# Dividing attention probabilities by their sums before the transposition, in a decoder of twelve stages

## What was changed

Each unit's probabilities are multiplied by the reciprocals of their row sums in place, in SBUF, before TensorE transposes them: two multiplications of 128x512 per batch on VectorE, with the reciprocal broadcast along the 128 keys of each head. The transposition now waits for this. The repetition of the reciprocals, their transposition (`divisors`), the copy of the turned reciprocals and the multiplication of the product (`divided`) are gone. ScalarE copies the product with the values from its bank to `oT` in the place of the copy of the turned reciprocals. Sum and reciprocal are computed in unit u itself when u is odd, not two units later (lag 3 becomes none).

```diff
--- before.py
+++ after.py
@@ -2581,11 +2581,11 @@
     U, PROJECTIONS = 2 * G, 2 * CH + G
     (ctx_in_even, ctx_in_odd, mask_in, xn_ready, xnT_psum, xnT_ready, projected, even_ready, odd_ready, named, order_psum,
      bias_ready, floor_steps, s_psum, raw_max, max_ready, shift_ready, e_ready, p_ready, t_psum, pt_ready, av_psum,
-     r_steps, sum_ready, rrep_ready, rT_psum, rT_ready, oT_ready, y_psum, x_part) = p.plan(
+     r_steps, sum_ready, normal_ready, oT_ready, y_psum, x_part) = p.plan(
         ctx_in_even=8, ctx_in_odd=8, mask_in=16, xn_ready=G, xnT_psum=1, xnT_ready=1, projection_psum=PROJECTIONS,
         even_projections_ready=PROJECTIONS // 2, odd_projections_ready=PROJECTIONS // 2, mask_named=1, mask_order_psum=1,
         mask_ready=1, floor_steps=4, s_psum=U, raw_max=U, max_ready=U, masked_shift_ready=G, masked_exp_ready=G, p_ready=U,
-        t_psum=U, pt_ready=U, av_psum=G, reciprocal_steps=G, masked_sum_steps=G, rrep_ready=G, rT_psum=G, rT_ready=G, oT_ready=G,
+        t_psum=U, pt_ready=U, av_psum=G, reciprocal_steps=G, masked_sum_steps=G, normalised=U, oT_ready=G,
         y_psum=G, expert_added=G)
     prep, = p.plan(stage_prepared=0)
     S_BANK, T_BANK, F_BANK, O_BANK, M_BANK = p.bank[0:2], p.bank[2:4], p.bank[4:6], p.bank[6], p.bank[7]
@@ -2600,7 +2600,7 @@
         probs, probsT = t("probs", [128, 4, CH * S]), t("probsT", [128, 4, CH * S])
         nmax, rsum, rrec, rowmax, eshift, e = (t(k, [128, G, HEADS]) for k in ("nmax", "rsum", "rrec", "rowmax", "eshift", "e"))
         pads, nfloor = t("pads", [128, 2, G]), t("nfloor", [128, 2, G])
-        rrep, rT, oT = t("rrep", [128, 2, HEADS * HD3]), t("rT", [128, CH * S]), t("oT", [128, CH * S])
+        oT = t("oT", [128, CH * S])
 
         def prepare(pool):
 
@@ -2687,7 +2687,7 @@
                                 done.then_inc(s_psum.sem, 1)
 
                 def transposes(g, u, first):
-                    pe.wait_ge(*p_ready.at(g, u + 1))
+                    pe.wait_ge(*normal_ready.at(g, u + 1))
                     if not (first and u < 2):
                         pe.wait_ge(*pt_ready.at(g, u - 1))
                     for ch in range(CH):
@@ -2709,16 +2709,10 @@
                                       tile_position=(0, 64 * r), skip_group_check=True)
                     last.then_inc(av_psum.sem, 1)
 
-                def divisors(g, b, first):
-                    pe.wait_ge(*rrep_ready.at(g, b + 1))
+                def output(g, b, first):
+                    pe.wait_ge(*oT_ready.at(g, b + 1))
                     if not (first and b == 0):
                         pe.wait_ge(*x_part.at(g, b))
-                    for ch in range(CH):
-                        last = nc.tensor.transpose(M_BANK[:, batch(ch)], rrep[:, b % 2, batch(ch)], p.ident[:])
-                    last.then_inc(rT_psum.sem, 1)
-
-                def output(g, b):
-                    pe.wait_ge(*oT_ready.at(g, b + 1))
                     for ch in range(CH):
                         last = mm(M_BANK[:, 0:D], lhsT=oT[:, batch(ch)], rhs=w["L3_xattn_Wout"][:, ch, :],
                                   start=(ch == 0), stop=(ch == CH - 1))
@@ -2738,11 +2732,10 @@
                             transposes(h, hu, first)
                         if u % 2 == 0 and not (first and u < 4) and (steps or u < 4):
                             h, ha, hu = before(g, a, u, 4, U)
-                            divisors(h, hu // 2, first)
                             values(h, ha, hu // 2, first)
                         if u % 2 == 1 and not (first and u < 5) and (steps or u < 5):
                             h, _, hu = before(g, a, u, 5, U)
-                            output(h, hu // 2)
+                            output(h, hu // 2, first)
                 all_groups(pe, units, U)
 
             @block.scalar
@@ -2765,10 +2758,10 @@
                     for u in range(steps or AFTER):
                         if u % 2 == 1 and not (first and u < 5) and (steps or u < 5):
                             h, _, hu = before(g, a, u, 5, U)
-                            act.wait_ge(*rT_psum.at(h, hu // 2 + 1))
+                            act.wait_ge(*av_psum.at(h, hu // 2 + 1))
                             if not (first and u == 5):
-                                act.wait_ge(*oT_ready.at(h, hu // 2))
-                            nc.scalar.activation(rT[:], M_BANK[:], ACT.Copy).then_inc(rT_ready.sem, 1)
+                                act.wait_ge(*y_psum.at(h, hu // 2))
+                            nc.scalar.activation(oT[:], O_BANK[:], ACT.Copy).then_inc(oT_ready.sem, 1)
                         if steps:
                             b, r = u // 2, u % 2
                             act.wait_ge(*max_ready.at(g, u + 1))
@@ -2830,23 +2823,17 @@
                         dve.wait_ge(*av_psum.at(g, u // 2 - 1))
                     v.tensor_copy(probsT[:, u % 4, :], T_BANK[u % 2][:]).then_inc(pt_ready.sem, 1)
 
-                def reciprocals(g, a, b, first):
+                def normal(g, a, b):
                     dve.wait_ge(*e_ready.at(g, b + 1))
                     v.scalar_tensor_tensor(rsum[:, b, :], e[:, b, :], pads[:, a, b:b + 1], rsum[:, b, :], ALU.mult, ALU.add)\
                         .then_inc(sum_ready.sem, 1)
                     dve.wait_ge(*sum_ready.at(g, b + 1))
                     v.reciprocal(rrec[:, b, :], rsum[:, b, :]).then_inc(r_steps.sem, 1)
                     dve.wait_ge(*r_steps.at(g, b + 1))
-                    if not (first and b < 2):
-                        dve.wait_ge(*rT_psum.at(g, b - 1))
-                    v.tensor_copy(rrep[:, b % 2, :].rearrange("p (c r d) -> p c r d", c=CH, r=2),
-                                  rrec[:, b, :].rearrange("p (r c) -> p c r", r=2).unsqueeze(3).to_broadcast([128, CH, 2, HD3]))\
-                        .then_inc(rrep_ready.sem, 1)
-
-                def divided(g, b):
-                    dve.wait_ge(*rT_ready.at(g, b + 1))
-                    dve.wait_ge(*av_psum.at(g, b + 1))
-                    v.tensor_tensor(oT[:], O_BANK[:], rT[:], ALU.mult).then_inc(oT_ready.sem, 1)
+                    for r in range(2):
+                        one = probs[:, (2 * b + r) % 4, :].rearrange("p (c k) -> p c k", c=CH)
+                        v.tensor_tensor(one, one, rrec[:, b, CH * r:CH * r + CH].unsqueeze(2).to_broadcast([128, CH, S]),
+                                        ALU.mult).then_inc(normal_ready.sem, 1)
 
                 def add_output(g, b):
                     dve.wait_ge(*y_psum.at(g, b + 1))
@@ -2859,9 +2846,6 @@
                         for u in range(U):
                             front(g, a, u)
                     for u in range(steps or AFTER):
-                        if u % 2 == 1 and not (first and u < 5) and (steps or u < 5):
-                            h, _, hu = before(g, a, u, 5, U)
-                            divided(h, hu // 2)
                         if steps and u % 2 == 0:
                             maxima(g, a, u)
                             maxima(g, a, u + 1)
@@ -2873,9 +2857,8 @@
                         if (steps or u < 2) and not (first and u < 2):
                             h, _, hu = before(g, a, u, 2, U)
                             copy_out(h, hu, first)
-                        if u % 2 == 1 and not (first and u < 3) and (steps or u < 3):
-                            h, ha, hu = before(g, a, u, 3, U)
-                            reciprocals(h, ha, hu // 2, first)
+                        if steps and u % 2 == 1:
+                            normal(g, a, u // 2)
                         if not last and u == 0:
                             front(g + 1, 1 - a, u)
                 all_groups(dve, units, U)
```

## What the kernel has to compute

```python
padded = -jax.lax.top_k(-idxs, num_support)[0]      # num_support = 5, padded with row Vv
vg = vision_pad[jnp.arange(Bb)[:, None, None], padded]
valid = padded != Vv
xn = layer_norm(x, ln_w, ln_b)
q = jnp.einsum('btc,ce->bte', xn, Wq) * SCALE
kv = jnp.einsum('btkc,ce->btke', vg, Wkv)
k, v = jnp.split(kv, 2, axis=-1)
...
sim = jnp.einsum('bthd,btkhd->bthk', qh, kh)
sim = sim + jnp.where(valid, 0.0, -10000.0)[:, :, None, :]
attn = jax.nn.softmax(sim, axis=-1)
attn = attn * valid[:, :, None, :].astype(attn.dtype)
out = jnp.einsum('bthk,btkhd->bthd', attn, vh).reshape(Bb, Tt, INNER)
return jnp.einsum('bte,ec->btc', out, Wout)
```

## Where the time went without the edit

| | before |
|---|---|
| median of 3 runs | 2735.48 us (2730.75 to 2741.59) |
| profiled execution: its own time | 2732.52 us |
| profiled execution: span | 2730.8 us |
| PE (TensorE matmul) busy over the span | 2184.7 us (80%) |
| DVE (VectorE) busy | 2066.4 us (76%) |
| ACT (ScalarE) busy | 1551.6 us (57%) |
| scores' exponentials of this stage, L2779, first and last start | 2336.8 and 2592.8 us |
| idle of ACT before them, all until DVE's L2822 | 99.1 us in 32 waits |

### Its profile

How to read it: one execution, slowest core, us unless ns; L and a number is a source line. 1 busy time by engine, 2 the same in 40 slices (tenths; PEclk the granted TensorE clock), 3 DMA queues, 4 the chain that set the end, 5 groups by cost and what they waited for, 6 DMA issues and landing times. The chain is left out here.

```text
span 2730.8 us, 58318 instructions
## 1 busy us (share of the span) xinstructions
PE 2184.7 (80%) x16940; PEld 1397.6 (51%) x16940; DVE 2066.4 (76%) x6508; ACT 1551.6 (57%) x6701; POOL 725.7 (27%) x1042
## 2 busy tenths in 40 slices
PE   5999799989998975387706888999878897999845
PEld 2555455557775554277603443555434554566633
DVE  6888799988886767744635776888788997577677
ACT  4777566653333432043305996777547877666557
POOL 2111323210000000775675663211142222000022
PEclk9999999999998986588957998999898988999967
DMA  5400100000000013175511000000000000000000
GB/s 190 156 1 1 36 13 24 24 1 1 0 0 1 0 39 149 52 244 196 189 52 47 1 1 16 17 22 10 1 1 2 2 1 13 20 16 15 1 8 24
DMA packets 58490, 108.42 MB, mean 40 GB/s; under 512 B 11728, under 2 KB 15376, under 8 KB 58000
## 3 DMA queue, kind: packets, MB, share of 16 engines
q1 hardware_dynamic: 40848, 72.28, 8.0%
q0 software_dynamic: 8192, 16.79, 2.1%
q10 hardware_dynamic: 9216, 16.78, 1.6%
HBM read 61.77 MB, written 44.04 MB: 39 GB/s over the span
## 5 line engine op out<-in xcount | busy, mean ns | idle before, releaser
L741 ACT ACTIVATE L0x_probs<-bank,L0x_nmax 128x128 f32<-128x128 f32 x512 | 180.1, 377 | 83.4 <-DVE L0x_nmax L769 82.6
L741 ACT ACTIVATE L2x_probs<-bank,L2x_nmax 128x128 f32<-128x128 f32 x512 | 180.2, 377 | 60.6 <-DVE L2x_nmax L775 58.2
L741 ACT ACTIVATE L0a_probs<-bank,L0a_nmax 128x128 f32<-128x128 f32 x512 | 180.2, 378 | 58.4 <-DVE L0a_nmax L775 54.1
L1126 ACT ACTIVATE L3a_probs<-L3a_scored,L3a_nmax 128x128 f32<-128x128 f32 x512 | 197.4, 390 | 16.6 <-POOL L3a_nmax L963 11.6
L2473 ACT ACTIVATE L2a_probs<-bank,L2a_nmax 128x128 f32<-128x128 f32 x512 | 180.1, 419 | 28.0 <-DVE L2a_nmax L2516 22.4
L2390 POOL TENSOR_TENSOR L2a_vmask<-L2a_v,L2a_temperature 128x512 f32<-128x512 f32 x128 | 131.0, 1047 | 74.9 <-PE bank L2407 68.0
L2779 ACT ACTIVATE L3x_probs<-bank,L3x_nmax 128x128 f32<-128x128 f32 x256 | 91.7, 389 | 99.1 <-DVE L3x_nmax L2822 99.1
L1689 POOL DMA_INDIRECT slot_x<-L1f_xn_all,L1f_rows x128 | 123.9, 968 | 78.4 <-DVE L1f_rows L1905 39.7
L1394 ACT ACTIVATE L0f_relu<-bank 128x512 f32<-128x512 f32 x128 | 75.7, 597 | 121.4 <-PE bank L1348 121.4
L1699 POOL DMA_INDIRECT L1f_got<-slot_y,L1f_rows x128 | 123.0, 961 | 67.4 <-issue 36.9
L1357 PEld LDWEIGHTS bank<-w_L_ffn_W,L0f_h 128*128 128x128 f32 x1024 | 124.1, 192 | 29.7 <-issue 29.7
(11 more groups left out here) (681 smaller groups left out, 6212.1 us busy)
## 6 DMA issues: line engine op xcount, KB each, us to landing
slot_x<-zeros SPq DMA_DIRECT2D x64, 256.0 KB, 3.4
L1f_x_in<-slot_x SPq DMA_DIRECT2D x64, 256.0 KB, 3.8
slot_y<-L1f_y ACTq DMA_DIRECT2D x64, 256.0 KB, 3.1
L1f_keys_w<-L_ffn_keys SPq DMA_DIRECT2D x8, 512.0 KB, 9.3
L1f_values_w<-L_ffn_values SPq DMA_DIRECT2D x8, 512.0 KB, 10.1
x_res<-x SPq DMA_DIRECT2D x4, 512.0 KB, 5.5
w_L_ffn_W<-L_ffn_W SPq DMA_DIRECT2D x2, 1024.0 KB, 6.1
L0x_ctxT<-ctx_T SPq DMA_DIRECT2D x8, 256.0 KB, 3.0
```

The costliest lines, as they stand in the source:

```text
L741: done = nc.scalar.activation(probs[:, u % 4, batch(c)], S_BANK[j][:, batch(c)], ACT.Exp, bias=nmax[:, b, h:h + 1], accum_out=rsum[:, b, h ...
L1126: done = nc.scalar.activation(probs[:, u % 4, batch(c)], scored[:, u % 4, batch(c)], ACT.Exp, bias=nmax[:, b, h:h + 1], accum_out=rsum[:, ...
```

## On the chip

Faster: a run takes 0.75% less time than it did.

| | before | after |
|---|---|---|
| median, the four runs of the comparison | 2733.59 us (2730.75 to 2741.59) | 2715.28 us (2713.10 to 2717.35) |
| ratio after to before | | 0.9925, 95% interval 0.9904 to 0.9945 |
| profiled execution: its own time, span | 2732.52, 2730.8 us | 2717.35, 2715.6 us |
| busy PE / DVE / ACT over the span | 2184.7 / 2066.4 / 1551.6 us | 2174.2 / 2070.9 / 1549.9 us |
| first scores of the stage to the next stage's first instruction | 269.9 us | 247.2 us |

The kernel is 18.3 us faster by the medians, and 2715.28 us stands beside the 2718 us that were forecast. The forecast started from 2735.48 us, the median of three runs; with the fourth run the median before is 2733.59 us.

A forecast was written before the change was run, and what follows sets the result against it. TensorE was taken to set the pace, with VectorE's chain about 0.2 us longer than its new loop. The terms 21 - 4 + 1 gave about 18 us, so 2718 us was predicted, range 2711 to 2729.

The forecast's parts named there:

- main mechanism: Steady part of the stage: TensorE, busy 31.56 of 32.00 us, sets the pace; without four transposes a batch could fall from 8.03 to 7.37 us.
- a loop that it priced: VectorE chain per batch: padding exponentials 5.62 us, sum and reciprocal 0.58, two multiplications 1.4; 7.6 us, about 0.2 above TensorE's loop.
- the sum was 21 us: Whole stage: transposes removed from TensorE, 0.66 us per batch over 32 batches, give 21 us before losses.
- the 0.69 us only as work that VectorE loses: VectorE per batch: loses 0.43 us repetition and 0.69 us output multiplication, gains two multiplications at 0.69 us; 0.26 us more.
- took about 4 us off: Lag of VectorE's longer loop: 0.4 to 0.6 us taken back per group of four batches, 4 us in all.
- named that batch: Batch in which VectorE also normalises the next group: adds some to the lag, no separate size given.
- 1 us to the drain: End of the stage: a shorter drain adds 1 us to the gain.
- the common rate to the last group: Last group: no term of its own; counted among 32 batches at 0.66 us, less 0.4 to 0.6 us per group.

## Looking back

### Why the prediction was right, and where its steps missed

The prediction said 2718 us; 2715.28 us was measured. Its main mechanism was right and its total came out, the latter with luck: a limit that it did not see was removed by the same change, and a loop that it priced was of no account.

- **The main cause.** TensorE was busy 31.56 of 32.00 us in the steady part of the stage and lost four transposes, 0.66 us, per batch of 8.03 us. With four transposes of no use put back in the same place, everything else as in the new kernel, a group of four batches went from 30.75 back to 33.02 us and the kernel to 2739.04 us, beside 2736.40 us of the old kernel on the same chip: the measured gain hangs on these transposes. The prediction said this, and that the sum was 21 us with the losses to be taken off.
- **What was not seen: a second limit just behind the first.** With the transposes taken out of the old kernel and nothing moved, a group fell only from 32.90 to 31.87 us, not to 30.75. A ring of 7.8 us became the limit: row maxima, exponentials and projection copies, ScalarE's copy, VectorE's multiplication of the output (0.69 us), the output product, the next scores. The change also takes that multiplication out of the ring, since the division now happens ahead of the transposition. Putting a VectorE copy of the same length back into that place raised a group from 30.75 to 31.76 us and the kernel to 2725.52 us; the same copy beside the ring left them at 30.76 and 2717.84 us. The prediction counted the 0.69 us only as work that VectorE loses. Of the 2.15 us per full group, 1.03 appear without moving the multiplication and the other 1.12 only with it, of which the copy put back accounts for 1.01; the move alone, with TensorE's work in place, gives nothing (33.02 us).
- **A step that was wrong: the multiplications as the new limit.** The prediction made a loop of 7.6 us of the padding's exponentials, sum, reciprocal and two multiplications, longer than TensorE's, and took about 4 us off for it. Measured, the loop is 7.34 us: 5.60 us to the end of the exponentials (5.62 forecast), 0.53 to the multiplications (0.58, counted from the start of the sum), and 1.21 to the next maxima (1.4). That is TensorE's own pace of 7.3 us. With the multiplications cut to one key in 128 a full group stayed at 30.75 us and VectorE waited 0.91 us instead. They cost nothing there. The sum of 7.6 us also skipped 0.60 us of the rows that it was read from, in which VectorE was still copying transposed probabilities ahead of the sum; with them it would have been 8.2 us. It was luck that this did no harm: with the four transposes gone, TensorE and with it that copy came 0.78 us earlier after the maxima, and the gap closed to 0.03 us.
- **The loss lay elsewhere.** Of 2.64 us of transposes per group, 2.15 appeared in the full groups. The batch in which VectorE also normalises the next group's rows kept its 8.0 us: TensorE, now early, waits for these rows, 2.7 us in six groups, and their transposes took 6.5 instead of 4.8 us. The prediction named that batch, but only as adding to VectorE's lag. When the rows were made ahead of one copy of 0.69 us, this batch fell to 7.57 us and a group to 30.34 us. On the other side, 2.3 us of idle time in six groups lay ahead of the old transposes, 0.8 of it put down to VectorE's addition out of their bank, and went with them.
- **A term that was too small: the end.** The prediction gave 1 us to the drain and nothing more than the common rate to the last group. The last group's three intervals fell from 23.9 to 18.6 us and the drain from 17.3 to 15.0 us. In the last group TensorE is not full. The turned reciprocals waited 1.8 us a batch there for VectorE's addition out of their bank, and held back the product with the values behind them; with transposes and their wait put back these intervals were 24.2 us again. Of the 5.3 us, 3.8 came when the transposes were left out of the old kernel (20.1 us), and about 1.2 of these came through TensorE's clock: one interval of the old kernel took 8.73 us at a granted clock of 0.80, beside 7.58 us at 1.00. With the transposes put back it was 8.63 us at 0.80 again, and in the last group of every kernel without them the clock stayed at 1.00; that their wait makes it fall is not shown. The other 1.5 us go with the ring; with the VectorE copy put back the intervals were 20.0 us. What shortened the drain was not taken apart.
- **Why the sum still came out.** In the full groups it came out by luck: 2.64 us less 0.5 for the loop is 2.14 us a group, and 2.15 was measured, but for another loss and only with the second limit gone. At the edges of the stage it was too low: 9.8 us measured (first group 2.2, last group 5.3, drain 2.3), about 5.3 forecast (two groups at 2.14 us and the drain's 1 us). The stage was thus 22.7 us shorter from its first scores, or 21.2 us from its first instruction, against about 18 forecast. The medians moved by 18.3 us, and the interval of the ratio (0.9904 to 0.9945) is 15 to 26 us, so the time of the kernel tells none of this.

The Trainium skill, "VectorE: DVE Perf Modes", section "Mode 2×_2P — use both read ports for one tensor", says that an fp32 operation with one source and its destination in SBUF makes two results per cycle, while an fp32 tensor_tensor stays at one. This case's traces agree: the repetition of the reciprocals, a copy within SBUF, took 0.43 us for 128x512, the multiplications 0.69 us from SBUF as from PSUM, and the copies out of PSUM 0.69 us.

The Trainium skill, "Perfetto Trace Analysis", section "Identifying the Most-Contended Engine", says to optimise the engine with the highest occupancy first, and to judge TensorE's headroom by MFU (its arithmetic as a share of the peak) and the busy share of its weight loads instead of its matmuls. Here the weight loads filled 21.21 of 32.00 us, less than VectorE's 22.94, and by that share VectorE would come first. The runs decide otherwise for the first half of the gain: TensorE, with matmuls over 31.56 us, set the 8.03 us, and 0.69 us more of VectorE work a batch beside the ring cost 0.01 us a group. The second half depended on VectorE after all, but through one link of 0.69 us and not through its load.

### What to carry to other kernels

When work is taken from the engine that sets the pace, the next limit may be a ring through several engines that waits only on order, not a busy engine: follow one period of it from an instruction to its next occurrence and add up the links, before and after. An operation moved out of such a ring can be worth nearly its full length in a batch (7.94 to 7.28 us for the 0.69 us here, in the second batch of a group) even where its engine has slack, and one moved into a wait costs nothing, so ask of each moved instruction in which chain it stands and not only how much load it is. An instruction in an in-order engine also carries its wait to all that stand behind it: here transposes of 0.66 us waited 1.8 us a batch in the last group, and the next product stood behind them. And where a stretch has idle time, look at the granted clock before a difference is put down to the change.

### What the runs showed of the hardware

- Two multiplications of 128x512 in fp32 with one operand broadcast along 128 keys took 1.29 us back to back in the merged rows, with a mean of 687 ns each: the broadcast costs nothing beside the 686 ns of the multiplication without it, and the second starts before the first is done by the record.
- VectorE at 28.27 us busy in 32.00 us did not lengthen a group at all (30.76 beside 30.75 us), as long as nothing in the ring waited for the added copy.
- The unchanged stages ahead of this one ended between 2310.2 and 2319.8 us in eight profiled executions of eight kernels. Lengths between the starts of instructions inside the stage show 0.4 us per group, where the time of the whole kernel does not.
- TensorE's granted clock fell at the edges of the stage in some profiles, to the lower of its two levels, 1.2 GHz, for a few microseconds. In the last group of the old kernel it was 0.50 from 2576 to 2578 us, and eight output products took 2.08 us instead of 1.16. TensorE had been idle for 1.80 us shortly before; the same wait one batch earlier was followed by no fall. Over the six full groups it was 1.00 in all eight kernels.
